# Layer 0 routing and experts as one unrolled block, with the layer norm on ScalarE and ranks from accumulating matmuls

## What was changed

Both phases of layer 0 become one block, `phase_ffn0`, without a barrier between them.

- ScalarE normalises a row tile (scale by the reciprocal deviation, bias by minus mean times it); VectorE keeps the modulation. GpSimd makes the bias.
- Layer 1's modulation matmuls stand at the block's start (two batches) and behind the logits (two).
- Token ranks: instead of a matmul with all ones and five doubling steps on VectorE, 31 matmuls in bf16 with all ones accumulate shifted one-hot columns into the bank that holds the triangular matmul. The counts per expert come from a reduction and one narrow matmul of their own. The owner list of the tiles moves ahead of the positions, one product moves to GpSimd, and the list of store rows, which nothing read, is gone.
- GpSimd issues all 40 row gathers one after the other, into the place of `M.h` and 8 spare tiles. The gate arithmetic follows them on GpSimd, each bounded gate in five operations as before, with the absolute value taken as sign times value.
- The pipeline over the 40 tiles is unrolled in full, without a hardware loop. Its steps and lags are the same.

```diff
-def variance_and_mean(dve, link, M, tiles, var_ready):
+def variance_and_mean(dve, link, M, tiles, var_ready, sign=1.0):
...
-    link(dve.tensor_scalar(mean, mean, 0.5, None, ALU.mult))
+    link(dve.tensor_scalar(mean, mean, 0.5 * sign, None, ALU.mult))
...
+class Dispatch:
...
+    def choose(self, dve, link):
+        dve.tensor_tensor(self.oh[:], self.t1[:], self.per_tile(self.first[:]), ALU.is_equal).then_inc(self.oh_ready, 1)
+        dve.wait_ge(self.oh_ready, 1)
+        link(dve.tensor_reduce(self.starts[:], self.oh[:].rearrange("p t e -> p e t"), AX.X, ALU.add))
+        dve.tensor_copy(self.cntp[:], self.starts[:]).then_inc(self.cnt_ready, 1)
+    def totals(self, dve, link):
+        E, pad, cz = self.E, self.E // 2, self.cz
+        dve.wait_ge(self.tot_mm, 1)
+        link(dve.tensor_scalar(self.starts[:], self.psN[:, 0:E], float(P - 1), None, ALU.add))
...
+        link(dve.tensor_tensor(self.starts[:], self.ends, cz[2][:, pad:pad + E], ALU.subtract))
+    def positions(self, dve, link):
+        dve.wait_ge(self.rank_mm, 1)
+        link(dve.scalar_tensor_tensor(out=self.t1[:], in0=self.per_expert(self.starts[:]), scalar=float(P),
+                                      in1=self.psR[:, 0:NT * self.E].rearrange("p (t e) -> p t e", e=self.E),
+                                      op0=ALU.mult, op1=ALU.add))
+        link(dve.tensor_tensor(self.t1[:], self.t1[:], self.oh[:], ALU.mult))
+        link(dve.tensor_reduce(self.posf[:], self.t1[:], AX.X, ALU.add))
+        dve.tensor_copy(self.M.slot[:], self.posf[:]).then_inc(self.slot_ready, 1)
+        dve.wait_ge(self.slot_ready, 1)
...
+    def blocks_of_tiles(self, pool):
+        pool.wait_ge(self.hi_ready, 1)
+        pool.tensor_tensor(self.who[:, :, 1, :], self.ohhi[:], self.M.ip1[:].unsqueeze(2).to_broadcast([P, NT, self.NS]),
+                           ALU.mult).then_inc(self.who_ready, 1)
...
+    def owners(self, dve, link):
+        NS = self.NS
+        link(dve.tensor_tensor(self.cmp[:], self.M.tiles[0:1, 0:NS].unsqueeze(2).to_broadcast([1, NS, self.E]),
+                               self.per_expert(self.ends[0:1, :], NS), ALU.is_ge))
+        link(dve.tensor_reduce(self.cmps[:], self.cmp[:], AX.X, ALU.add))
+        link(dve.tensor_scalar(self.cmps[:], self.cmps[:], float(self.E - 1), None, ALU.min))
+        dve.tensor_copy(self.M.expert[:, 0:NS], self.cmps[:]).then_inc(self.expert_ready, 1)
...
+    def ranks(self, pe):
+        E, flat = self.E, self.oh[:].rearrange("p t e -> p (t e)")
+        pe.wait_ge(self.oh_ready, 1)
+        pe.matmul(self.psR[:, 0:NT * E], self.M.trib[:], flat, start=True, stop=False)
+        pe.wait_ge(self.cnt_ready, 1)
+        pe.matmul(self.psN[:, 0:E], self.M.onesb[:], self.cntp[:], start=True, stop=True).then_inc(self.tot_mm, 1)
+        for d in range(1, NT):
+            mm = pe.matmul(self.psR[:, d * E:NT * E], self.M.onesb[:], flat[:, 0:(NT - d) * E], start=False, stop=(d == NT - 1))
+        mm.then_inc(self.rank_mm, 1)
...
-def phase_experts0(nc, D, M):
...
+def phase_ffn0(nc, D, M):
...
+        hT = n.sb("hT", [P, NT * P])
+        h1 = [hT[:, i * F0:(i + 1) * F0] for i in range(RING)]
+        h1T = [hT[:, (RING + i) * F0:(RING + i + 1) * F0].rearrange("p (c t) -> p c t", c=FC0) for i in range(RING)]
+        xn = [n.sb(f"xn{i}", [P, TB, P]) for i in range(2)]
+        xT = [v[:, 0:GT, :] for v in xn]
+        y = [v[:, GT:2 * GT, :] for v in xn]
...
+        spare = n.sb("spare", [P, NS - NT, P])
+        ohlo = [M.Q[q][:].rearrange("p c (t j) -> p (c t) j", j=P)[:, h * 8:(h + 1) * 8, :] for q in range(2) for h in range(2)]
...
+        def row_tile(k):
+            return M.h[:, k, :] if k < NT else spare[:, k - NT, :]
...
-                for g in range(2, NS0 // GT):
-                    pool.wait_ge(x_T, g - 1)
-                    for t in range(GT):
-                        gather_tile(pool, M, g * GT + t)
...
+                link = Link(pool, pool_step)
+                pool.wait_ge(var_ready, 1)
+                for b in range(B):
+                    tiles = slice(b * TB, (b + 1) * TB)
+                    link(pool.tensor_tensor(M.rstd[:, tiles], M.ln_v[:, tiles], M.half[:, tiles], ALU.pow))
+                    if b == 0:
+                        pool.wait_ge(mean_ready, 1)
+                    pool.tensor_tensor(nmr[:, tiles], M.mean[:, tiles], M.rstd[:, tiles], ALU.mult).then_inc(rstd_ready, 1)
+                disp.blocks_of_tiles(pool)
+                pool.wait_ge(h_stored, 16 * B)
+                pool.wait_ge(h_T, 2 * B)
+                pool.wait_ge(disp.idx_ready, 1)
+                for k in range(NS):
+                    pool.indirect_dma_start(
+                        out=row_tile(k), out_offset=None, in_=M.hrows0[:, :],
+                        in_offset=bass.IndirectOffsetOnAxis(ap=M.gidx[:, k:k + 1], axis=0)).then_inc(got[k // GT], 16)
+                bounded_gate_on(pool, link, M, tmp, 0, GB)
+                pool.wait_ge(mod_out, B)
+                cb = M.mod[:, 1, :, CB * P:(CB + 1) * P]
+                link(pool.tensor_scalar(cb, cb, 1.0, None, ALU.add))
+                bounded_gate_on(pool, link, M, tmp, 1, GA)
+                bounded_gate_on(pool, link, M, tmp, 1, GB)
+                for s in got:
+                    pool.wait_ge(s, 16 * GT)
+            @block.scalar
+            def _(act):
+                def normalise(b):
+                    act.wait_ge(rstd_ready, b + 1)
+                    if b >= 2:
+                        act.wait_ge(h_ready, b - 1)
+                    for t in range(TB):
+                        i = b * TB + t
+                        ins = act.activation(xn[b % 2][:, t, :], M.x[:, i, :], ACT.Identity, bias=nmr[:, i:i + 1],
+                                             scale=M.rstd[:, i:i + 1])
+                    ins.then_inc(norm_done, 1)
...
+                def modulated(b):
+                    act.wait_ge(mod_mm, b + 1)
+                    act.activation(M.mod[:, 1, b, :], mod_ps[b % 2][:, 0:6 * P], ACT.Copy).then_inc(mod_out, 1)
+                for b in range(3):
+                    normalise(b)
+                turned(0)
+                normalise(3)
+                for b in range(1, B):
+                    turned(b)
+                modulated(0)
+                modulated(1)
+                act.wait_ge(shifted, 1)
+                act.activation(disp.t1[:], disp.t1[:], ACT.Exp).then_inc(exp_done, 1)
+                modulated(2)
+                modulated(3)
+                for k in range(NS + LAG_T):
...
+            @block.vector
+            def _(dve):
+                link = Link(dve, dve_step)
+                variance_and_mean(dve, link, M, slice(0, NT), var_ready, -1.0)
+                dve.memset(M.onesb[:], 1.0).then_inc(mean_ready, 1)
+                dve.tensor_copy(M.trib[:], M.tri[:])
+                clear_heads(dve, M)
+                disp.clear(dve, link)
+                for b in range(B):
+                    dve.wait_ge(norm_done, b + 1)
+                    q = b % 2
...
+                link(dve.tensor_tensor(M.gate[:], disp.first[:], disp.posf[:], ALU.mult))
+                disp.lowest(dve, link, lg)
+                disp.choose(dve, link)
+                disp.totals(dve, link)
...
+                for q in range(4):
+                    disp.lanes(dve, q)
+                disp.sources(dve, link)
+                expert = {}
+                for k in range(NS + LAG_Y):
+                    if 1 <= k < NS + 1:
+                        j = k - 1
+                        if j % GT == 0:
+                            fetch(nc, M, mybir.EngineType.DVE, expert, j, E)
...
+                modulation_of(0)
+                modulation_of(1)
...
+                modulation_of(2)
+                modulation_of(3)
+                disp.ranks(pe)
+                disp.inverse(pe)
+                expert = {}
+                pe.wait_ge(disp.expert_ready, 1)
+                pe.wait_ge(mod_out, B)
+                for k in range(NS + LAG_Y):
+                    q = k // GT
+                    if k < NS and k % GT == 0:
+                        pe.wait_ge(got[q], 16 * GT)
+                        if q >= 2:
+                            pe.wait_ge(xT_ready, q - 1)
                         for t in range(GT):
...
-                    with Names(nc) as turned:
-                        M.hT = turned.sb("hT_l0", [P, NT * P])
-                        phase_route(nc, D, M, 0)
-                    phase_experts0(nc, D, M)
+                    phase_ffn0(nc, D, M)
...
```

More of the change, by code:

```diff
@@ L56, in __call__ @@
         self.eng.wait_ge(self.sem, self.base + self.n)
-LASTING = 32
+LASTING = 16
 AHEAD0 = 8
@@ L931, in move_tiles, with bounded_gate_on @@
         sp.wait_ge(stored[q], 16 * (ng // 2))
-def phase_experts0(nc, D, M):
-    S = Steps(NS0, LAG_Y)
-    U = S.UNROLL
-    with Names(nc, "e0_") as n:
+def bounded_gate_on(eng, link, M, tmp, l, g):
```

(172 more changed lines are left out.)

76 lines of the change are left out of this document (73 added, 3 removed).

## What the kernel has to compute

```python
h = layernorm(x) * (1 + scale) + shift            # per batch, from c @ wmod
logits = h @ Wr + br                              # 4096 x 8
probs = softmax(logits); gate = max(probs); idx = argmax(probs)
h1 = maximum(einsum('th,ehf->etf', h, W1) + b1, 0)    # 8 experts, 128 -> 512
ye = einsum('etf,efh->eth', h1, W2) + b2              # 512 -> 128
y = einsum('te,eth->th', onehot(idx), ye) * gate
x = x + bounded_gate * y
```

## Where the time went without the edit

| what | value |
|---|---|
| median of 3 runs | 1382.34 us (1380.2 to 1382.53) |
| profiled execution | 1380.77 us, span 1378.6 us |
| busy over the span | PE 79%, VectorE 71%, ScalarE 53%, GpSimd 19% |
| last work of linear attention (VectorE) | until about 107.3 us |
| VectorE, normalising 8 tiles of a batch | 2.14 us, from 124.17; next batch from 129.44 |
| TensorE, 120 to 130 us | busy 10.00 of 10 us, granted clock 0.50 of full |
| first eight row gathers issued | 166.96 to 176.43 us, 0.95 us each, 1.25 us apart when nothing delays them |
| last gate arithmetic on VectorE ends | 176.50 us |
| transposes of two successive groups of four tiles | 256.08 and 265.32 us |
| last bias of the experts | 280.97 us; first gather of the next phase 286.14 us |

### Its profile

One profiled execution on the slowest core, in us unless ns is written; L12 is line 12 of the kernel. 1 busy time (PEld: TensorE's weight loads), 2 busy tenths in 40 slices (PEclk: granted clock), 3 DMA queues, 4 the chain that ended last, 5 costly groups with the idle time before them and its releaser, 6 DMA issues. The chain is left out here.

```text
span 1378.6 us, 23771 instructions
## 1 busy us (share of the span) xinstructions
PE 1089.3 (79%) x8488; PEld 491.1 (36%) x8489; DVE 980.2 (71%) x1524; ACT 732.7 (53%) x1455; POOL 256.3 (19%) x366
## 2 busy tenths in 40 slices
PE   5866369926673899999999999999999875288736
PEld 3655247712231122222222222222222762157424
DVE  6776834425773999999999999999991766135414
ACT  3231113301221199999999999999999214014201
POOL 2111143135642000000000000000000313500260
PEclk8995679966776599999999999999999956689968
DMA  5602012222669101111111111111000020103211
GB/s 179 242 1 62 6 39 58 36 69 39 127 153 187 50 3 30 30 30 30 30 30 30 30 30 29 30 30 22 11 3 2 2 115 19 42 24 107 78 51 46
DMA packets 96602, 73.54 MB, mean 53 GB/s; under 512 B 42196, under 2 KB 80596, under 8 KB 95736
## 3 DMA queue, kind: packets, MB, share of 16 engines
q1 hardware_dynamic: 92152, 63.31, 19.9%
q0 software_dynamic: 4352, 8.92, 2.7%
HBM read 41.59 MB, written 30.54 MB: 52 GB/s over the span
## 5 line engine op out<-in xcount | busy, mean ns | idle before, releaser
L1501 DVE TENSOR_REDUCE mx<-at_psA 128x1 f32<-128x1024 f32 x512 | 585.1, 1217 | 25.6 <-PE at_psA L1434 25.4
L1540 ACT ACTIVATE at_pt<-at_psS 128x512 f32<-128x512 f32 x1024 | 548.3, 596 | 36.8 <-PE at_psS L1456 17.0
L1469 PE MATMUL at_acc<-at_pt,V 128*32 128x256 f32 x4096 | 327.8, 392 | 15.6 <-ACT attn L1531 13.9
L1434 PE MATMUL at_psA<-K,Q 48*128 48x512 bf16 x1024 | 319.8, 395 | 25.5 <-PEq L1150 20.3
L1456 PE MATMUL at_psS<-Q,K 51*128 51x512 bf16 x1024 | 309.5, 384 | 0.0
L1469 PEld LDWEIGHTS at_acc<-at_pt,V 128*32 128x32 f32 x4096 | 81.8, 108 | 210.6 <-ACT at_pt L1540 110.6
L1434 PEld LDWEIGHTS at_psA<-K,Q 48*128 48x128 bf16 x1024 | 57.0, 95 | 248.8 <-DVE mx L1501 195.0
L1512 POOL TENSOR_TENSOR mr<-zeros,mx 128x16 f32<-128x16 f32 x32 | 7.1, 223 | 563.0 <-DVE mx L1501 563.0
L1456 PEld LDWEIGHTS at_psS<-Q,K 51*128 51x128 bf16 x1024 | 62.7, 93 | 18.1 <-ACT at_pt L1540 12.6
L1055 ACT ACTIVATE e_h1T<-e_ps 128x512 f32<-128x512 f32 x40 | 23.9, 597 | 61.9 <-PE e_ps L999 44.5
L575 POOL DMA_INDIRECT rows<-hrows,gidx x40 | 38.5, 964 | 95.1 <-DVE gidx L754 48.2
(11 more groups left out here) (250 smaller groups left out, 1451.1 us busy)
## 6 DMA issues: line engine op xcount, KB each, us to landing
Q<-q_rows SPq DMA_DIRECT2D x32, 192.0 KB, 4.6
K<-k_rows SPq DMA_DIRECT2D x32, 192.0 KB, 5.2
result<-e_y SPq DMA_DIRECT2D x22, 256.0 KB, 2.3
w<-in_w SPq DMA_DIRECT2D x2, 2048.0 KB, 12.4
k_rows<-p_part SPq DMA_DIRECT2D x8, 512.0 KB
sorted<-zeros SPq DMA_DIRECT2D x1, 3072.0 KB, 15.0
q_rows<-p_part SPq DMA_DIRECT2D x4, 768.0 KB
e_rows<-sorted SPq DMA_DIRECT2D x12, 256.0 KB, 2.9
```

Source lines behind the costliest of these rows:

```text
L1434: mm = pe.matmul(psA[t][:, c * 512:(c + 1) * 512], Q[g % NBUF][rows, pair, q0:q0 + P], K[g % NBUF][rows, pair, c * 512:(c + 1) * 512], sta ...
L1469: mm = pe.matmul(acc[VW * h:VW * (h + 1), cols], V[g % NBUF][:, kc, h * (HD + 1):h * (HD + 1) + VW], pt[s % 2][:, h, cols], start=(kc == 0 ...
L1501: dve.tensor_reduce(mx[v % 2][:, h, qt:qt + 1], psA[t][:], AX.X, ALU.max).then_inc(a_max, 1)
L1540: act.activation(pt[s % 2][:, head_at(s, j), :], psS[k % 3][:], ACT.Exp, scale=INV_SCALE).then_inc(s_out, 1)
```

## A guess before measuring

The prediction took the routing chain, then TensorE in the expert loop, as the limits. 11.5 us at the seam, including the earlier gather, and 2 in the loop made about 13.5 us: 1369 us, range 1359 to 1380.

## Measured

Slower: a run takes 2.1% more time than it did.

The changed kernel takes 1411.84 us (median of 8 runs, 1405.65 to 1416.03) against 1382.55 us before: ratio 1.021, 95% interval 1.0186 to 1.0234. It is slower by 29 us. The profiled execution took 1414.41 us, its span is 1412.6 us, 34.0 us more than the 1378.6 before.

A forecast was written before the change was run, and what follows sets the result against it.

The forecast's parts named there:

- The step that failed: Expert loop: it stays at 9.2 us per four tiles, with the early gathers and the gates on GpSimd hidden there.
- The rival that was named: Experts: 40 straight-code tiles, all gathers in flight, bring four more 4 us gaps; 16 us lost, about 1387; slower 0.06.
- Front up to the logits without gain: Before routing's logits: normalising moves to ScalarE, TensorE already fills 5.3 us per batch; no gain, logits some 2.5 us later.
- Logits to index list 6 to 7 us shorter: Routing chain, 26.2 us before: scan leaves, owner computation overlaps rank matmuls, a 1.48 us product moves to GpSimd; 6 to 7 us off.
- First gather at 163: End of routing: the first gather issues at about 163 instead of 166.96.
- First transpose 11 to 12 us earlier: Routing to experts: TensorE needs only four gathers and starts at about 169 instead of 180.60; 11 to 12 us.
- that seam: Between the eighth gather's issue at 176.43 and the first expert transpose at 180.60, after VectorE's gate arithmetic and a new block.
- Steady loop at TensorE's rate: Expert loop: held by TensorE, busy 15.00 of 15 us once warm; stays at 9.2 us per four tiles.
- The 2 us to be won there: Expert loop: ScalarE's 5.70 us gap before 195.41 may go or come back; counted as 2 us net.

## Review

### Why the prediction was wrong

The forecast was 1369 us, faster, by a sum of 13.5 us; the kernel is slower by 29 us, 1411.84 against 1382.55.

**The step that failed** is the sentence that the early gathers are hidden in the steady expert loop: they were taken to cost nothing there, without a reason given, and the loop to stay at 9.2 us per four tiles. In fact GpSimd's 40 indirect gathers, issued back to back from 167 to 217 us, hold up TensorE's signals (semaphore updates) to ScalarE and VectorE: transposes that ended at 184.88 us were copied out at 223.01, a product that ended at 183.59 was read at 212.99. TensorE is busy 7.48 of the 41 us from 182 to 223, and the experts take 135.3 us instead of 100.4. This is the main cause, and the runs show it from each side:

- the changed kernel with only its gathers held two groups ahead takes 1380.48 us, with the experts at 100.5 us;
- with TensorE waiting until all gathers have landed, the same unrolled code takes 96.0 us for the experts without such a wait (1420.04 us in all, since the wait itself costs 47.6);
- with the 40 gathers replaced by plain loads from SyncE, which leaves out the sorting of the rows, it takes 1370.15 us, with the experts at 96.8 us;
- the old, looped kernel with 24 extra row gathers that nobody reads takes 1407.5 us against 1380.73, and TensorE never waits for a row in it.

By which path the gathers delay those signals stays open: no view shows it, and no run separated GpSimd's own work for a gather from what its queue then writes. How the delay builds up stays open too: in the same run of gathers TensorE's transposes that ended at 180.95 us were still taken up by ScalarE at 180.99, and a signal from ScalarE to TensorE arrived within 0.12 us in the middle of the stall.

**The rival that was named**, that straight code (all 40 tiles unrolled, without a loop) with all gathers in flight brings more gaps where no data is missing, like the 5.70 us for which ScalarE stood in the kernel before, had the right sign and the right symptom. But it blamed the straight code along with the gathers and priced 16 us from that one gap. The straight code by itself costs nothing (96.0 us). The Trainium skill says the same in "Runtime: NRT & Kernel Launch", section "Instruction fetch mechanics": a long kernel needn't fit the instruction memory, and crossing into the next block is mostly hidden; the 96.0 us agree. A gap priced by its length of before was too small. That gap, 189.71 to 195.41 us, lay beside eight gathers that GpSimd issued back to back behind the zeroing of semaphores; these are the first and the last of them:

```profile
184.69 0.95 POOL L575 DMA_INDIRECT rows<-hrows,gidx  x1 [7.31 <-issue]
193.44 0.94 POOL L575 DMA_INDIRECT rows<-hrows,gidx  x1 [0.30 <-issue]
```

Later in that loop, at four gathers per 9.2 us, the longest such wait was 2.3 us. Beside sixteen gathers in a row, at the start of the kernel that holds them two groups ahead, it was 5.8; beside fourteen, in the loop with the extra gathers, 10.6; beside all forty, 30.9. The longest wait is the one beside the longest run, but the two don't go in step.

**A second cost wasn't seen at all.** The one large block owns 46 semaphores, and GpSimd zeroes them ahead of the next phase's first gather, 7.0 us from 311.6 to 318.6, where it zeroed 10 before in 1.4. The kernel before zeroed 26 more, but at the seam that was merged away, beside TensorE's first work on the experts. With the gathers held two groups ahead and the zeroing moved behind the projection's gathers as well, the kernel takes 1372.94 instead of 1380.48 us. That is why holding the gathers back alone only brings the kernel back to level.

**The terms of the sum:**

- Front up to the logits without gain, these about 2.5 us later: right in kind; 3.4 us, once the 1.15 us by which linear attention ended later are taken off. ScalarE's normalising took 12.5 us, not 9.1.
- Logits to index list 6 to 7 us shorter: it is 4.5 us. One instruction accounts for 2.2 us, about all of the shortfall. VectorE's product over 1280 columns took 2.73 us while GpSimd made the other half. Before, VectorE made both, in 0.55 and 1.48 us, so the move that was to save 1.48 us cost 0.70. The Trainium skill, "SBUF — State Buffer", section "Who interferes with whom", says that some VectorE forms, tensor_scalar among them, can contend with GpSimd for a shared pair of ports, and that whichever starts later blocks for the other's whole instruction. The trace agrees in size: 2.73 us is close to 0.55 and GpSimd's 2.34 one after the other, 2.89. It doesn't show which came later: VectorE's record starts 0.04 us ahead of GpSimd's, though it was VectorE that lost. No run took the two apart.
- First gather at 163: it came at 166.95, where it had been, since what the chain gained the logits and the later end of linear attention had lost.
- First transpose 11 to 12 us earlier: 7.0, at 173.58. The wait for all eight gathers and the new block did leave the path; the earlier gather that the term included was missing. The gate arithmetic, named as part of that seam, wasn't on it: it ended at 176.50, and GpSimd still waited for the last of the eight to land until 179.1.
- Steady loop at TensorE's rate: right wherever the gathers are slow or over (TensorE busy 84.96 of 87 us with the gathers held two groups ahead). The 2 us to be won there didn't come: 100.5 us with the gathers held back, 100.4 before. The gates on GpSimd were hidden: they ran beside the experts in the run of 96.0 us.

With both unseen costs taken off, by holding the gathers back and zeroing later, the gain is 1382.23 − 1372.94 = 9.3 us, about two thirds of the 13.5 forecast. What the forecast lacked was what the released engine did to its neighbours.

### What to carry to other kernels

Don't let GpSimd run its indirect gathers as far ahead as buffers allow while TensorE feeds other engines: with four per group of tiles the experts took 100.4 us here, against 96.0 with all gathers over, three more per group cost 27 us of the kernel, 40 in a row cost 35 us of the experts, and a wait for the consumer's progress repairs it. A "remote" wait with no missing data, even one of 5.70 us, is a reason to look at what another engine issues beside it, before more of that is issued. When blocks are merged, count the semaphores that are zeroed at the end, and see which engine does it, what it has to do next, and whether the old seam had hidden them.

### What the runs showed of the hardware

- While GpSimd issued indirect gathers about 1.25 us apart, signals from TensorE to ScalarE and VectorE came up to 38.1 us late (184.88 to 223.01); the one signal from ScalarE to TensorE in that stretch did not (0.12 us). Plain loads by SyncE at 123 GB/s had no such effect: the experts took 96.8 us beside them.
- Zeroing a semaphore on GpSimd with its drain took 7.0 / 46 = 0.15 us, so that 46 of them took as long as five or six issues of a gather at 1.25 us.
- A VectorE product of 128x1280 bf16 went from 0.55 to 2.73 us beside a GpSimd product of the same size.
